# A graph layer with a mixture of experts: 36 page slots for 40, an earlier first down projection, router logits with nodes on the partitions

**Trace summary.** The page is one execution under the profiler, slowest core; times in us unless marked ns, Lnnn a source line. Parts: engine busy times, 40 slices in busy tenths (PEclk is TensorE's granted clock), DMA queues, the critical chain, the costliest instruction groups (busy, mean ns, idle before and its releaser), DMA issues. The chain is left out here.

```text
span 473.4 us, 8597 instructions
## 1 busy us (share of the span) xinstructions
PE 358.5 (76%) x2621; PEld 231.9 (49%) x2621; DVE 335.5 (71%) x765; ACT 243.1 (51%) x461; POOL 162.2 (34%) x165
## 2 busy tenths in 40 slices
PE   0015895999999999999949999956858612887862
PEld 0004563666666666666525555524435212765651
DVE  4799896968989999964035877665798552667662
ACT  1145783768576757565017565606754102655651
POOL 6740052003756657310000000020155670466665
PEclk9999997999999999999988999985997655889795
DMA  7860000399945051100009992000011125922222
GB/s 221 254 30 0 1 1 1 79 325 291 56 146 171 9 177 46 48 5 0 1 6 175 194 185 28 0 3 1 1 57 58 60 97 165 334 80 79 83 80 85
DMA packets 54592, 43.03 MB, mean 91 GB/s; under 512 B 24581, under 2 KB 48763, under 8 KB 54552
## 3 DMA queue, kind: packets, MB, share of 16 engines
q1 hardware_dynamic: 50600, 32.35, 31.5%
q0 software_dynamic: 3952, 10.17, 6.4%
HBM read 19.74 MB, written 20.14 MB: 84 GB/s over the span
## 5 line engine op out<-in xcount | busy, mean ns | idle before, releaser
L289 PE MATMUL h_ps<-at,xhl 128*128 (+1 forms) x800 | 150.1, 337 | 0.3 <-ACT at L330 0.2
L330 ACT ACTIVATE at<-build_ps 128x500 f32 (+1 forms) x160 | 103.3, 730 | 56.5 <-PE build_ps L282 55.8
L289 PEld LDWEIGHTS h_ps<-at,xhl 128*128 (+1 forms) x800 | 76.2, 99 | 49.9 <-issue 4.1
L252 DVE TENSOR_TENSOR zoh<-iota,z 128x1008 f16<-128x1008 f16 x80 | 62.9, 786 | 24.2 <-PE build_ps L282 23.8
L252 DVE TENSOR_TENSOR soh<-iota,slo 128x1024 f16<-128x1024 f16 x80 | 75.8, 948 | 0.0
L282 PE MATMUL build_ps<-zoh,soh 128*128 128x126 f16 x640 | 54.3, 232 | 13.9 <-DVE soh L252 12.1
L282 PEld LDWEIGHTS build_ps<-zoh,soh 128*128 128x128 f16 x640 | 44.7, 104 | 28.4 <-DVE soh L252 11.3
L528 POOL TENSOR_SCALAR xs<-xs 128x1024 f32<-128x1024 f32 (+2 forms) x10 | 25.7, 2570 | 55.5 <-ACT xs L612 55.1
L897 PE MATMUL up_ps<-hs,w1s 128*128 128x400 f16 x192 | 36.2, 349 | 6.2 <-DVE hs L982 6.2
L1221 POOL MEMSET four<- 128x128 f16 x1 | 0.2, 205 | 111.9 <-POOLq L829 111.9
L1231 POOL DMA_INDIRECT out_dram<-og,xs x24 | 25.5, 1063 | 29.5 <-DVE og L1393 22.3
(11 more groups left out here) (221 smaller groups left out, 609.5 us busy)
## 6 DMA issues: line engine op xcount, KB each, us to landing
by_expert<-xs SPq DMA_DIRECT2D x1, 7224.0 KB, 31.8
xs<-in_L_ffn_W_dram SPq DMA_DIRECT2D x8, 512.0 KB, 4.1
halves<-xs SPq DMA_DIRECT2D x16, 256.0 KB, 3.1
xs<-by_expert SPq DMA_DIRECT2D x12, 259.0 KB
xt<-in_x_dram SPq DMA_DIRECT2D x4, 640.0 KB, 4.5
yT<-by_expert SPq DMA_DIRECT2D x8, 259.0 KB
ew<-halves SPq DMA_DIRECT2D x2, 1024.0 KB, 15.1
ew<-xs SPq DMA_DIRECT2D x1, 2048.0 KB, 20.2
```

What stands on the lines that cost most here:

```text
L252: dve.tensor_tensor(to[:, u].rearrange("p b (i two) -> p b i two", two=2), iota16[:, 0:n].rearrange("p (i two) -> p i two", two=2).unsquee ...
L289: last = pe_.matmul(self.h_ps[:, g % 2, k, 0:GN], xhl[:, bass.ds(t, 1), part, k * P:(k + 1) * P].rearrange("p a b -> p (a b)"), self.at[:, ...
L330: act_.activation(to.rearrange("p t (b r) -> p b t r", r=W), fr.rearrange("p b (t r) -> p b t r", r=W), ACT.Copy).then_inc(self.s_at, 1)
```

**Old kernel.**

| what | value |
|---|---|
| time, median of 3 | 475.86 us (473.5 to 476.66) |
| the profiled execution: its time, its span | 475.12 us, 473.4 us |
| PE, DVE, ACT, POOL busy over the span | 358.5, 335.5, 243.1, 162.2 us |
| router, 340 to 350 us: PE, DVE, ACT, POOL busy; granted clock | 7.01, 9.04, 5.68, 2.98 us; 1.00 |
| pages, 420 to 440 us: the same | 15.18, 12.91, 10.70, 13.04 us; 0.93 |
| pages, 440 to 450 us: the same | 9.83, 7.80, 6.49, 6.62 us; 0.71 |
| end, 460 to 474 us: the same | 2.41, 2.91, 2.55, 7.62 us; 0.60 |

**Reference program.**

```python
x = x + _L0_gnn_ref(_layernorm(x, axis=-1), src, dst, ...)
x = x + _L0_ffn_ref(_layernorm(x, axis=-1)[None], ...)[0]

# _L0_ffn_ref
logits = xf @ router_w.T + router_b          # 3125 x 32
idx = jnp.argmax(logits, axis=-1)
w1t = jnp.take(W1, idx, axis=0)              # 256 x 64 for each node
h = jax.nn.relu(jnp.einsum('nd,ndh->nh', xf, w1t) + jnp.take(b1, idx, axis=0))
w2t = jnp.take(W2, idx, axis=0)              # 64 x 256 for each node
out = jax.nn.relu(jnp.einsum('nh,nhd->nd', h, w2t) + jnp.take(b2, idx, axis=0))
```

**Modification.** FIRST goes from 40 to 36, so PAIRS goes from 20 to 18. The first pair's down projection, relu and sum are issued ahead of the second pair's up projection and of the third pair's low half. The logits are computed as nodes x experts, straight into the tile `lt_ps` that the choice reads: the turned nodes are the weights, the router's matrix is streamed, and the bias comes from a matmul of a row of ones with the bias row. The copy by ScalarE and the five transposes of each block are gone. The output's spare rows stay as they are.

```diff
-        rbT = sb("rbT", [NE, 1], F32)
+        rb_row = sb("rb_row", [1, NE], F32)
+        ones_row = sb("ones_row", [1, P], F32)
...
-        FIRST = ceil_div(NE, SLOTS) * SLOTS + SLOTS
+        FIRST = NE + NE // 8
...
                 turn(0)
                 turn(1)
                 up(0)
-                for j in range(PAIRS):
+                turn(2)
+                es_ = experts_of(0)
+                down(0, es_)
+                up(1)
+                for j in range(1, PAIRS):
...
                 hidden(0)
-                for j in range(PAIRS):
+                normalise(3)
+                relu(0)
+                high(2)
+                hidden(1)
+                for j in range(1, PAIRS):
...
                     if j + 3 < PAIRS:
                         normalise(j + 3)
+                    if j == 0:
+                        add(0)
...
-                    add(j)
+                    if j > 0:
+                        add(j)
...
-                def logits(b, i):
-
-                    pe.wait_ge(s_xTk, b * UNITS + ceil_div((i + 1) * HB, 2 * P))
-                    if b >= 1:
-                        pe.wait_ge(s_lk, b)
-                    for k in range(KD):
-                        last = pe_.matmul(l_ps[0:NE, i, 0:HB], rwT[:, k, :], xT[:, b % 2, k, i * HB:(i + 1) * HB],
-                                          start=(k == 0), stop=(k == KD - 1))
-                    if i == 1:
+                def logits(b, js):
+
+                    for j in js:
+                        pe.wait_ge(s_xTk, b * UNITS + j // 2 + 1)
+                        if j == 0 and b >= 1:
+                            pe.wait_ge(s_oh, b)
+                        to = lt_ps[:, j * NE:(j + 1) * NE]
+                        pe_.matmul(to, ones_row[:], rb_row[:], start=True, stop=False)
+                        for k in range(KD):
+                            last = pe_.matmul(to, xT[:, b % 2, k, j * P:(j + 1) * P], rwT[:, k, :], start=False,
+                                              stop=(k == KD - 1))
+                    if js[-1] == LB - 1:
                         last.then_inc(s_l, 1)
-
-                def turn_logits(b):
...
-                    logits(b, 0)
+                    logits(b, range(0, 2))
                     if b == NB - 1:
                         first_new_page(b - 1)
-                    logits(b, 1)
+                    logits(b, range(2, LB - 1))
                     if b == NB - 1:
                         rank_and_shifts(b - 1)
-                    turn_logits(b)
+                    logits(b, range(LB - 1, LB))
...
-                def keep_logits(b):
...
-                    keep_logits(b)
...
-                    vec.wait_ge(s_lT, b + 1)
+                    vec.wait_ge(s_l, b + 1)
```

More of the change, by code:

```diff
@@ L445, in _ @@
                     (bet[:], beta.rearrange("(k p) -> p k", p=P)),
-                    (rbT[:], rb.rearrange("(e a) -> e a", a=1)),
+                    (rb_row[:], rb.rearrange("(a e) -> a e", a=1)),
                     (rwT[:, 0, :], rw[:, 0:P].rearrange("e p -> p e")),
@@ L508, in _ @@
                 pool_.memset(ones32[:], 1.0).then_inc(s_late, 1)
+                pool_.memset(ones_row[:], 1.0).then_inc(s_late, 1)
                 for c in range(BC):
@@ L542, in _ @@
                 last.then_inc(s_hc, 1)
-                pe.wait_ge(s_late, 3)
+                pe.wait_ge(s_late, 4)
                 for c in range(BC):
@@ L687, in _ @@
                 unpack_rows(link, 0, 1)
-                vec.wait_ge(s_late, 3)
+                vec.wait_ge(s_late, 4)
                 one.vector_group(vec, 0)
@@ L1436, in gnn_moe_kernel @@
             xT = sb("xT", [P, 2, KD, BN_], F32, ctx)
-            lT = sb("lT", [NE, 2, BN_], F32, ctx)
             lmax = sb("lmax", [P, LB], F32, ctx)
@@ L1498, in gnn_moe_kernel @@
             s_l = sem("logits_done", ctx)
-            s_lk = sem("logits_kept", ctx)
-            s_lT = sem("logits_turned", ctx)
             s_oh = sem("onehot_ready", ctx)
@@ L1606, in turn_x @@
                     last.then_inc(s_xT, 1)
-                def logits(b, i):
-                    pe.wait_ge(s_xTk, b * UNITS + ceil_div((i + 1) * HB, 2 * P))
-                    if b >= 1:
-                        pe.wait_ge(s_lk, b)
-                    for k in range(KD):
-                        last = pe_.matmul(l_ps[0:NE, i, 0:HB], rwT[:, k, :], xT[:, b % 2, k, i * HB:(i + 1) * HB],
-                                          start=(k == 0), stop=(k == KD - 1))
-                    if i == 1:
-                        last.then_inc(s_l, 1)
-                def turn_logits(b):
[L1620 to L1626, removed]
+                def logits(b, js):
[9 more added lines that the diff above has]
+                    if js[-1] == LB - 1:
+                        last.then_inc(s_l, 1)
                 def count_tokens(b):
```

**Outcome.** The kernel now needs 2.2% more time.

The kernel became slower. The median is 486.34 us (483.64 to 489.16) against 475.89 us for the kernel before: the ratio is 1.0222, with a 95% interval of 1.0188 to 1.0256. The profiled execution took 486.50 us and its span is 481.5 us, 8.1 us longer than before.

The account below looks back on a forecast made before the run. The prediction took GpSimd's queue of stores to bound the end, and the multiply ring of PE, ScalarE and VectorE the stores before it. It summed 475.9 - 5.2 - 1 = 469.7 us and predicted 469.8 us, range 464.5 to 474.

Parts of the forecast that it names:

- The stores, 5.2 us: Queue of scatters at the kernel's end: four stores fewer, at 1.0 + 0.3 us each, take 5.2 us off.
- the two rounds of turns, projections and sums: Page loop: two rounds of PE, ScalarE and VectorE work go too, but lie beside the stores and add nothing.
- the 22.3 us of waiting for sums: Before the final stores: GpSimd idle time put down to VectorE's sums, so PE, ScalarE and VectorE set the pace.
- The early down projection, 0 us: First pair of pages: first store starts 1 to 2 us sooner, but counted as 0, give or take 1 us.
- TensorE gains nothing and may lose 0.5 us: Router logits: fifteen small matmuls replace four wide ones, loading full 128 x 128 weights for 32 columns; loss up to 0.5 us.
- the former 3.3 + 0.5: Router chain in the kernel before: 3.31 us of logits and 0.51 us of transposes.
- In the middle blocks VectorE is the limit: Router: only the first and last blocks gain from dropping copy and transposes, so 1 us is counted.
- the copy and the transposes that were to give back 1 us: Router: dropping them saves about 1.3 us a block on the chain, counted as 1 us in all.
- The fallback: Pages: data filling more than 36 makes all 56 recompute, at least 73 us, about 550 us; nearly all of chance 0.13.

**Why the prediction was wrong.**

The forecast was 469.8 us, faster by 1.3%; the kernel took 486.3 us, slower by 2.2%. The main cause is the router's logits on TensorE. Written with nodes on the partitions they are 15 matmuls a block, and each float32 matmul of them is two passes, so 30 passes, each with its own load of weights of 128 columns. At the higher level of the clock, 2.4 GHz, they take 4.5 us a block, where the old logits and their transposes took TensorE 2.8 us; and the kernel also ran more of them at the lower level, 1.2 GHz, where a block took 7.8 us. The router grew from 73.7 to 89.2 us. With the old logits put back alone it took 73.5 us, and the kernel 1.0% less than before; with the new logits alone the kernel took 3.5% more.

**The stores, 5.2 us: near in size, the pace misread.** Four stores fewer were to give 4 x 1.3 us, and the two rounds of turns, projections and sums that go with them nothing. With 36 slots as the only change, the stretch from the last dispatch to the last store shrank by 6.1 us in the trace; in the full change it shrank by 7.0 us. But the sums of the pairs came 3.2 us apart, with 40 slots and with 36, while a pair's two stores take 2.6 us, and from GpSimd's last wait for a sum to the last store it took 15.8 us with either. So the reading nearer to the trace is two rounds fewer at 3.2 us, 6.4 us, an estimate; no run separates the rounds from the stores. Of the 22.3 us of waiting for sums from which the prediction took the pace, 16.4 us were the one wait ahead of the first store. The time gained less than the stretch: with 36 slots alone it was 0.6% (0.3 to 1.0%), about 3 us, as the end behind the last store became longer (see below).

**The early down projection, 0 us: held within the 1 us allowed, as far as it could be seen.** The first store started 0.6 us sooner after the last dispatch with it (17.28 us against 17.90 us, old logits and 36 slots in both), not the 1 to 2 us forecast, and the stretch up to the last store was no shorter (74.64 against 74.39 us). On top of the new logits, the slots and the early projection together shortened that stretch by 7.8 us (81.26 to 73.47 us), so up to 1.7 us for it are not ruled out.

**"TensorE gains nothing and may lose 0.5 us": the step that failed.** The prediction counted fifteen small matmuls and priced none of them. The kernel before already showed what was needed. Its trace listed the old logits, four matmuls a block, as eight entries, so two passes each. And its turns of pages, which load the same 128 x 128 float32 weights, stood there with a mean load of 212 ns. Thirty passes at about 0.2 us are 6 us, an estimate, not the former 3.3 + 0.5. It would have been rough, as loads overlap: in the new kernel a load took 186 ns and more at the higher level, while the passes started 0.15 us apart (0.26 us at the lower one).

The bias alone was a third of the passes. A pass over one row was no cheaper than one over 128 rows: the loads of the one-row weights took 181 ns at least, those of the full ones 186 ns. The Trainium skill, page "TensorE: Matmul & The Clock Gate", section "LDWEIGHTS (loading the stationary operand)", says that a load's time goes by its columns and not by its rows; these two durations agree. Writing the bias of all five tiles with one matmul took the router down by 11.0 us and the kernel from 2.2% above the kernel before to 0.2% above it. The rest of the swap was cheap at an equal clock. At the higher level the 20 passes over the turned nodes take 2.8 us a block (4 x 0.14 us a tile), and the old form's 8 passes, each with 32 columns of weights and 320 columns streamed, and five transposes took 2.8 us too.

**"In the middle blocks VectorE is the limit": true of the kernel before, false after.** The busy share of an engine was taken as fixed while the change added work to another. VectorE's wait for logits went from 1.6 us to 13.4 us. And the copy and the transposes that were to give back 1 us did go, but the time they freed lay on an engine that then waited: ScalarE waited 21.3 us for turned tiles, after 5.7 us before.

**The clock was left out.** The granted clock from 340 to 360 us fell from 0.84 to 0.59. At 2.4 GHz a tile's six passes start 0.90 us after those of the tile before, at 1.2 GHz 1.55 us, so the fall makes the same work 1.7 times as dear, and the turns too. How large was its part? Added up from the spacing of their starts, the logits of the five blocks held TensorE for 34.6 us in the new kernel, and for 16.6 us with their transposes in the one before. At the levels that the five blocks had before (the first half and half, three high, the last low) the new passes would take about 27 us, some 10 us of it for the bias. So by this estimate about 11 of the 18 us added on TensorE are passes, nearly all of them the bias, and about 7 us are the fall of the clock. How the 15.6 us of the router split, no run separates. With one bias matmul 11.0 us of them came back, but most passes then also ran at the higher level, so the clock has a part in that. With 128 columns streamed a pass in place of 32 besides, the granted clock was nearly that of the kernel before (0.82 and 0.67 over 340 to 380 us, against 0.84 and 0.76), and the router, 80.7 us, stayed 7.0 us longer than before; but a block's logits then took 4.2 us at the higher level, against 3.1 us with 32 columns, so those 7.0 us are not the price of the narrow passes either.

**The fallback did not come.** It was the strongest way to the slow side in the prediction, at 550 us and a chance of 0.13. The data fit in 36 pages; the real way to the slow side was a term inside the sum.

**What stays open.** Of the 10.5 us about 3 lie behind the last store. From its start to the end of the measured time the profiled executions took 5.2 us in the kernel before and 8.2 us with the whole change, but also 9.1 us with 36 slots alone, 9.1 us with the old logits put back, 8.8 us with the new logits alone, and 7.2 and 7.5 us with one bias matmul, of 32 columns and of 128. Only one execution of the kernel before was profiled. Where these microseconds are counted varies. The time exceeded the profiled span by 3.9 to 5.2 us with the whole change and by 1.6 to 2.2 us in every execution with either half of it alone. With one bias matmul it was about 4 us in three executions and under 2 us in seven, at nearly the same times (481.4 to 482.8 and 481.4 to 484.1 us): there the span was shorter, not the time longer. No run shows what takes them.

**What to carry to other kernels.**

Before swapping the operands of a float32 matmul, count the passes on both sides, and price them by how far apart such passes start in the trace, at either level of the clock; the duration of a single load overlaps its neighbours. An operand with a contraction of one row is not a small matmul: write a bias once over all the columns that share the weights. Price every term of a change on the engine that receives it, and then ask whether the engine that limited the stretch before still does. And when a wait is summed over a group, look whether one long wait at the start makes up most of it.

**What was not expected of the hardware.**

A pass with one row of weights cost as much as a full one: 0.28 us beside 0.25 us at the low clock. Streams of 128 columns in place of 32 cost 0.29 us in place of 0.25 us a pass at the low clock; in the kernels with one bias matmul the granted clock with them was 0.82 and 0.67 in place of 0.67 and 0.59 in the two stretches of 20 us from 340 us, without a gain. And an engine that never rests can run at half clock: from 330 to 340 us TensorE of the new kernel was busy for 10.00 of 10 us, 9.09 us of weight loads among them, at a granted clock of 0.50. The Trainium skill, page "TensorE: Matmul & The Clock Gate", section "What's actually happening", ties the clock to how busy the engine has recently been; in those 10 us busy time as the profile counts it did not raise it.
